# One DMA queue: all loads first, or loads that take turns with the first eight stores

## Chip, cores, metric

One Trainium2 chip, eight cores, each with its own quarter of the rows and half of the output columns; the cores exchange nothing. The metric is the device time of the slowest core, in microseconds.

## What is computed

```python
# r_feature_emb: (2048, 32, 64) float32; bilinear_W: (496, 64, 64) float32
i_idx, j_idx = jnp.triu_indices(32, k=1)      # 496 pairs of fields, i < j
v_i = feature_emb[:, i_idx, :]
v_j = feature_emb[:, j_idx, :]
proj = jnp.einsum('bpd,pde->bpe', v_i, bilinear_W)
return proj * v_j                              # (2048, 496, 64)
```

The output is four times as many bytes as the two inputs together on each core: 32.5 MB against 8.3 MB.

## The kernel before

A core has 512 rows of x in four tiles of 128 rows (`x_sb`, one load of 1 MB each, L131 to L132) and eight chunks of weights (`w_raw`, one load of about half a MB each, L134 to L135). A chunk holds the pairs of four fields. A step is one chunk with one tile: 32 steps, with the tile running fastest, so steps 0 to 3 use w0 with x0 to x3, steps 4 to 7 use w1, and so on.

In a step TensorE transposes four fields of the tile by two matmuls against an identity (`turn`, L185 to L199), ScalarE copies the result from PSUM to SBUF by three copies (L176 to L178), TensorE multiplies it with the weights in three units of one or two field halves (`products`, L201 to L214), and VectorE multiplies each PSUM result with the other field of the pair into a stage buffer (L245). One stage buffer of about 1 MB is a step's output; there are 16. SyncE stores it by one DMA (L151).

Order. Every load and store is issued by SyncE on one queue. It first issues all twelve loads, in the order w0, x0, w1, x1, x2, x3, w2 to w7 (L137 to L142). Then, for each step s, it waits until store s-2 has landed (`IN_FLIGHT = 2`, L149), until VectorE has finished the step's three units (L150), and issues store s. TensorE issues the turns of later steps behind unit 0 of the current one (L225 to L227): step 0 issues turn(1), step 1 turn(2), step 2 turn(3), step 3 turns 4 and 5, and from then on each step one turn, two steps ahead. A turn of steps 0 to 3 waits for its tile of x (L189), and TensorE does nothing else while it waits. Chunk c's products wait for w_c at step 4c (L222).

Of the kernel before, what the change touches and what calls it, by code (L numbers as in the profile page):

```python
# [10 lines left out]
def bilinear_interaction_kernel(  # L11
# [23 lines left out]
    TILES = B // ROWS  # L35
    DUOS = F // 2
    CHUNKS = DUOS // 2
# [4 lines left out]
    XT_STEPS = 5  # L42
    STAGES = 16
    IN_FLIGHT = 2
    FIRST_WS = 2
    W_COLS, CHUNK_COLS = w.shape[2], out.shape[2]

    def pairs_of(field):
        return F - 1 - field

    def chunk_fields(c):

        low, high = c, DUOS - 1 - c
        return [2 * low, 2 * low + 1, 2 * high, 2 * high + 1]
# [10 lines left out]
    def unit_of(c, k):  # L65

        low, high = c, DUOS - 1 - c
        if k == 2:
            spans = [(2 * high + 1 - half, 0, pairs_of(2 * high + 1 - half)) for half in range(2)]
        else:  # L70
            spans = []
            for half in range(2):
                n = pairs_of(2 * low + half)
                first = (n + 1) // 2
                spans.append((2 * low + half, 0, first) if k == 0 else (2 * low + half, first, n))
        return [(half, field, p, q) for half, (field, p, q) in enumerate(spans) if q > p]

    UNITS = 3

    def halves_through(half, s, k):  # L80

        return sum(half == h for b in range(s + 1) for j in range(UNITS if b < s else k + 1)
                   for h, _, _, _ in unit_of(b // TILES, j))
# [15 lines left out]
    with ExitStack() as ctx:  # L99
# [29 lines left out]
        @block.sync  # L129
        def _(sp):  # L130
            def load_x(t):  # L131
                sp.dma_start(x_sb[:, t].rearrange("b f d -> b (f d)"), x_v[t, :, :]).then_inc(x_loaded[t], 16)  # L132

            def load_w(c):  # L134
                sp.dma_start(w_raw[c][:, :], w[c, :, :]).then_inc(w_loaded[c], 16)  # L135

            for n in range(TILES):  # L137
                if n < FIRST_WS:
                    load_w(n)
                load_x(n)  # L140
            for c in range(FIRST_WS, CHUNKS):
                load_w(c)  # L142

            for s in range(STEPS):
                c, t = divmod(s, TILES)
                if s >= IN_FLIGHT:

                    f = s - IN_FLIGHT
                    sp.wait_ge(stored[f % STAGES], 16 * (f // STAGES + 1))  # L149
                sp.wait_ge(unit_done, UNITS * (s + 1))  # L150
                sp.dma_start(out_v[c, t, :, :], stage[:, s % STAGES, :]).then_inc(stored[s % STAGES], 16)  # L151


            for s in range(STEPS - STAGES, STEPS):
                sp.wait_ge(stored[s % STAGES], 16 * (s // STAGES + 1))
# [24 lines left out]
        @block.tensor  # L180
        def _(pe):

            pe.wait_ge(ident_ready, 1)

            def turn(s):  # L185

                c, t = divmod(s, TILES)
                if c == 0:
                    pe.wait_ge(x_loaded[t], 16)  # L189
                if s >= TURN_BANKS:  # L190

                    pe.wait_ge(xT_ready, s - TURN_BANKS + 1)
                fields = chunk_fields(c)
                for g in range(2):
                    first = fields[2 * g]
                    done = nc.tensor.transpose(turn_bank[s % TURN_BANKS][:, g * ROWS:(g + 1) * ROWS],  # L196
                                               x_sb[:, t, first:first + 2].rearrange("b m d -> b (m d)"),
                                               ident[:, :])
                done.then_inc(turned, 1)  # L199

            def products(s, k):  # L201

                c, number, stacked = s // TILES, UNITS * s + k, xT[s % XT_STEPS]
                if number >= SLOTS:

                    pe.wait_ge(unit_done, number - SLOTS + 1)
                g = 1 if k == 2 else 0
                for half, field, p, q in unit_of(c, k):
                    start = pairs_of(2 * c + half) if g else 0
                    nc.tensor.matmul(slot[number % SLOTS][:, half * BANK:half * BANK + (q - p) * E],  # L210
                                     stacked[half * D:(half + 1) * D, g * ROWS:(g + 1) * ROWS],
                                     w_raw[c][half * D:(half + 1) * D, (start + p) * E:(start + q) * E],
                                     start=True, stop=True,
                                     tile_position=(half * D, 0)).then_inc(products_ready[half], 1)  # L214

            turn(0)
            for s in range(STEPS):
                c, t = divmod(s, TILES)

                pe.wait_ge(xT_ready, s + 1)  # L220
                if t == 0:
                    pe.wait_ge(w_loaded[c], 16)  # L222
                for k in range(UNITS):
                    products(s, k)
                    if k == 0:  # L225
                        for ahead in turns_at[s]:
                            turn(ahead)  # L227

# [72 lines left out]
```

## Time and profile before

| | |
|---|---|
| median of 3 runs | 125.52 us (125.33 to 125.72) |
| profiled execution, device time | 125.93 us |
| its span, slowest core (core 6) | 124.2 us |
| spans of the eight cores | 121.2 to 124.2 us |
| VectorE busy | 79.2 us (64%) |
| TensorE matmuls busy | 81.9 us (66%) |
| moved by the hardware queue | 40.77 MB |

The profile's page cuts the span in 40 slices and gives each engine's busy share as a digit in tenths; under it stand the busy share of the 16 DMA engines and the GB/s that they moved. Tables of stretches give the same for stretches that are chosen, on any core. The span is 1.7 us shorter than the device time of the same execution.

### The profile page before, as it was taken

How to read it: one execution, taken by the hardware profiler on the slowest of the kernel's cores; microseconds unless marked ns; L12 is line 12 of the kernel's file. 1: busy time of each engine (PE TensorE's matmuls, PEld its weight loads, DVE VectorE, ACT ScalarE, POOL GpSimd, SP SyncE). 2: the span in 40 equal slices, each digit the busy share in tenths (PEclk: the TensorE clock that was granted, in tenths of full speed). 3: DMA queues.
4: the chain of work that ended last, by engine and by line, in shares of the span. 5: the costliest groups of instructions: out<-in, count | busy, mean ns of one | idle time of the engine just before them, and what ended most of it. 6: DMA issues, size and time to landing. Idle time of an engine off the chain costs nothing.

```text
span 124.2 us, 1362 instructions; the slowest of 8 cores (121.2 to 124.2 us)
## 1 busy us (share of the span) xinstructions
PE 81.9 (66%) x440; PEld 39.1 (32%) x440; DVE 79.2 (64%) x188; ACT 26.5 (21%) x97; POOL 0.7 (1%) x6
## 2 busy tenths in 40 slices
PE   0005799999999999999999999999983000000000
PEld 0002244544454445445544544454430000000000
DVE  0000449999999999999999999999998000000000
ACT  4002103352243224323422332242200000000000
POOL 2000000000000000000000000000000000000000
PEclk9999999999999999999999999999999555555555
DMA  2999999999896899999989999959998999999994
GB/s 36 278 300 328 338 322 309 311 353 436 338 368 240 368 384 338 348 355 333 363 307 366 358 348 338 355 212 409 343 350 325 353 345 361 348 350 348 353 368 179
DMA packets 6343, 40.85 MB, mean 329 GB/s; under 512 B 704, under 2 KB 704, under 8 KB 5824
## 3 DMA queue, kind: packets, MB, share of 16 engines
q1 hardware_dynamic: 6336, 40.77, 92.4%
q8 instruction: 3, 0.05, 0.3%
q14 instruction: 4, 0.03, 0.2%
HBM read 8.26 MB, written 32.51 MB: 328 GB/s over the span
## 4 chain that ended last, share of the span: by engine, by line
DVE 47%; PE 17%; DMA 10%; issue 2%; SPq 1%; DVEq 0%
DVE stage L245 47%; PE slot L210 14%; DMA x_sb<-x 10%; PE turn_bank L196 3%; SPq L135 1%; DVEq L99 0%; SPq L132 0%
## 5 line engine op out<-in xcount | busy, mean ns | idle before, releaser
L245 DVE TENSOR_TENSOR stage<-slot,x_sb 128x448 f32<-128x448 f32 (+12 forms) x188 | 79.2, 498 | 16.5 <-PE slot L210 16.3
L210 PE MATMUL slot<-w_raw,xT 64*128 64x448 f32 (+12 forms) x376 | 71.7, 494 | 1.9 <-ACT xT L178 0.9
L210 PEld LDWEIGHTS slot<-w_raw,xT 64*128 64x128 f32 x376 | 32.5, 190 | 26.4 <-issue 10.0
L176 ACT COPY xT<-turn_bank 128x128 f32<-128x128 f32 x32 | 8.5, 266 | 60.8 <-PE turn_bank L196 60.7
L196 PE MATMUL turn_bank<-ident,x_sb 128*128 128x128 f32 x64 | 14.3, 309 | 10.6 <-DMA x_sb<-x 10.6
L196 PEld LDWEIGHTS turn_bank<-ident,x_sb 128*128 128x128 f32 x64 | 6.6, 145 | 28.1 <-issue 23.4
L177 ACT COPY xT<-turn_bank 64x128 f32<-64x128 f32 x32 | 8.4, 263 | 0.4
L178 ACT COPY xT<-turn_bank 64x128 f32<-64x128 f32 x32 | 8.2, 258 | 0.4
L176 ACT ACT_TABLE_LOAD x1 | 1.3, 1283 | 0.7 <-PEq L286 0.7
L162 POOL TENSOR_SCALAR_AFFINE_SELECT ident<-ident 128x128 f32<-128x128 f32 x1 | 0.3, 294 | 0.2 <-POOL ident L160 0.2
L160 POOL MEMSET ident<- 128x128 f32 x1 | 0.2, 206 | 0.3 <-POOLq L286 0.3
L286 POOL MEMSET const-bfloat16-1.0<- 128x1 bf16 x1 | 0.1, 102 | 0.0
L286 POOL MEMSET const-uint8-127<- 128x1 uint8 x1 | 0.1, 102 | 0.0
L286 POOL MEMSET const-float32-0.0<- 128x1 f32 x1 | 0.1, 99 | 0.2 <-issue 0.2
L286 POOL MEMSET const-float32-1.0<- 128x1 f32 x1 | 0.1, 99 | 0.0
## 6 DMA issues: line engine op xcount, KB each, us to landing
out<-stage SPq DMA_DIRECT2D x32, 992.0 KB, 5.9
x_sb<-x SPq DMA_DIRECT2D x4, 1024.0 KB, 13.3
w_raw<-w SPq DMA_DIRECT2D x8, 496.0 KB, 20.0
```

The source lines that it names most:

```text
L135: sp.dma_start(w_raw[c][:, :], w[c, :, :]).then_inc(w_loaded[c], 16)
L160: nc.gpsimd.memset(ident[:, :], 0.0).then_inc(ident_zero, 1)
L162: nc.gpsimd.affine_select(out=ident[:, :], in_=ident[:, :], compare_op=ALU.not_equal, fill=1.0, base=0, pattern=[[-1, ROWS]], channel_mult ...
L176: nc.scalar.copy(stacked[:, 0:ROWS], turn[:, 0:ROWS])
L177: nc.scalar.copy(stacked[0:D, ROWS:2 * ROWS], turn[D:2 * D, ROWS:2 * ROWS])
L178: nc.scalar.copy(stacked[D:2 * D, ROWS:2 * ROWS], turn[0:D, ROWS:2 * ROWS]).then_inc(xT_ready, 1)
L196: done = nc.tensor.transpose(turn_bank[s % TURN_BANKS][:, g * ROWS:(g + 1) * ROWS], x_sb[:, t, first:first + 2].rearrange("b m d -> b (m d)"),
L210: nc.tensor.matmul(slot[number % SLOTS][:, half * BANK:half * BANK + (q - p) * E], stacked[half * D:(half + 1) * D, g * ROWS:(g + 1) * ROW ...
L245: done = nc.vector.tensor_tensor(stage[:, s % STAGES, a * E:(a + q - p) * E].rearrange("b (p e) -> b p e", e=E), slot[number % SLOTS][:, h ...
L286: nc = _bacc.Bacc("TRN2", target_bir_lowering=False, num_devices=1)
```

## The change

SyncE issues only x0, w0, x1 and x2 ahead of the loop over steps. x3 follows store 0, and w1 to w7 follow stores 1 to 7, one behind each. In steps 0 to 2 TensorE issues the turn of the next step behind the last unit (k = 2) instead of behind unit 0; from step 3 on it stays behind unit 0.

```diff
-    FIRST_WS = 2
@@
-            for n in range(TILES):
-                if n < FIRST_WS:
-                    load_w(n)
-                load_x(n)
-            for c in range(FIRST_WS, CHUNKS):
-                load_w(c)
+            load_x(0)
+            load_w(0)
+            load_x(1)
+            load_x(2)
@@
                 sp.dma_start(out_v[c, t, :, :], stage[:, s % STAGES, :]).then_inc(stored[s % STAGES], 16)
+
+                if s == 0:
+                    load_x(3)
+                elif s < CHUNKS:
+                    load_w(s)
@@
                 for k in range(UNITS):
                     products(s, k)
-                    if k == 0:
+
+                    if k == (UNITS - 1 if s < TILES - 1 else 0):
                         for ahead in turns_at[s]:
                             turn(ahead)
```

## Rows read from the trace of the kernel before

**Rows 1.** The page: busy time, two engines in the 40 slices, the chain by engine.

```profile
PE 81.9 (66%) x440; PEld 39.1 (32%) x440; DVE 79.2 (64%) x188; ACT 26.5 (21%) x97; POOL 0.7 (1%) x6
...
DVE  0000449999999999999999999999998000000000
...
DMA  2999999999896899999989999959998999999994
...
DVE 47%; PE 17%; DMA 10%; issue 2%; SPq 1%; DVEq 0%
```

**Rows 2.** The page: the DMA queue, and the DMA issues with their sizes.

```profile
q1 hardware_dynamic: 6336, 40.77, 92.4%
...
out<-stage SPq DMA_DIRECT2D x32, 992.0 KB, 5.9
x_sb<-x SPq DMA_DIRECT2D x4, 1024.0 KB, 13.3
w_raw<-w SPq DMA_DIRECT2D x8, 496.0 KB, 20.0
```

**Rows 3.** SyncE's three DMA lines, core 6: first and last issue, time to landing.

```profile
L132 SPq DMA_DIRECT2D x_sb<-x x4: 421/548/897, 1.2 to 3.6; - x4
...
DMA to landing us min/median/max: 8.5/13.3/17.1
...
L135 SPq DMA_DIRECT2D w_raw<-w x8: 377/681/1103, 0.7 to 7.7; - x8
...
DMA to landing us min/median/max: 4.2/20.0/22.5
...
L151 SPq DMA_DIRECT2D out<-stage x32: 332/332/348, 18.2 to 119.2; - x32
...
DMA to landing us min/median/max: 4.5/5.9/14.9
```

**Rows 4.** Stretches of core 6; the last two columns are DMA share and GB/s.

```profile
2.00:10.00 8.00, 0.20 (x1) 0.23 (x2) 0.00 (x0) 0.02 (x1) 0.00 (x0) 1.00 0.94 271
10.00:14.00 4.00, 2.53 (x6) 0.57 (x5) 0.46 (x1) 0.79 (x3) 0.00 (x0) 1.00 1.00 320
14.00:28.00 14.00, 13.64 (x62) 6.67 (x64) 11.17 (x23) 4.72 (x18) 0.00 (x0) 1.00 0.98 326
...
28.00:32.00 4.00, 4.00 (x22) 1.80 (x22) 3.92 (x11) 1.09 (x5) 0.00 (x0) 1.00 1.04 435
32.00:40.00 8.00, 7.91 (x48) 3.89 (x46) 7.92 (x20) 2.76 (x11) 0.00 (x0) 1.00 0.86 315
40.00:54.00 14.00, 14.00 (x84) 6.89 (x80) 14.00 (x36) 4.01 (x16) 0.00 (x0) 1.00 0.96 353
...
95.00:123.00 28.00, 0.00 (x0) 0.00 (x0) 0.74 (x2) 0.00 (x0) 0.00 (x0) 0.53 0.98 351
```

**Rows 5.** Stretches of the same kind, the first on core 4, the second on core 7.

```profile
29.00:32.00 3.00, 3.00 (x18) 1.22 (x14) 2.92 (x8) 0.79 (x3) 0.00 (x0) 1.00 1.01 423
...
100.00:120.00 20.00, 0.00 (x0) 0.00 (x0) 0.00 (x0) 0.00 (x0) 0.00 (x0) 0.50 0.95 339
```

**Rows 6.** Instructions of core 6 up to the first store: start us, us, instruction.

```profile
9.80 0.66 PE L196 MATMUL turn_bank<-ident,x_sb 128*128 128x128 f32 x2 [9.80 <-DMA x_sb<-x]
...
11.36 2.07 PE L210 MATMUL slot<-w_raw,xT 64*128 64x512 f32 x4 [0.90 <-ACT xT L178]
...
14.21 0.69 PE L196 MATMUL turn_bank<-ident,x_sb 128*128 128x128 f32 x2 [0.77 <-DMA x_sb<-x]
...
14.82 3.64 PE L210 MATMUL slot<-w_raw,xT 64*128 64x480 f32 x10
...
16.82 1.32 DVE L245 TENSOR_TENSOR stage<-slot,x_sb 128x480 f32<-128x480 f32 x3 [2.02 <-PE slot L210]
```

**Rows 7.** The first stretch of core 6.

```profile
0.00:2.20 2.20, 0.00 (x0) 0.00 (x0) 0.00 (x0) 1.28 (x1) 0.70 (x6) 1.00 0.03 2
```

**Rows 8.** The first transposes on core 0.

```profile
8.87 0.66 PE L196 MATMUL turn_bank<-ident,x_sb 128*128 128x128 f32 x2 [8.87 <-DMA x_sb<-x]
```

## Prediction, made before the changed kernel ran

> **What bounds the kernel now.** I read the page first [rows 1]: VectorE is busy for 79.2 us of a span of 124.2, TensorE's matmuls for 81.9, and both have stopped by the 31st of the 40 slices, while the DMA engines' digit is 9, seldom less, from the second slice to the last. So the chain of waits, which names VectorE for 47%, is not the limit of the whole: VectorE ends by 96 us (31 slices of 3.1 us), and for 28 us more only stores run. The queue table [rows 2] shows one hardware queue, 40.77 MB (8.26 read, 32.51 written), at 92.4% of 16 engines. The limit is the time that this queue needs for its bytes, plus any time in which it has none.
>
> The DMA lines of SyncE [rows 3] give the order. Twelve loads are issued between 0.7 and 7.7 us; the first store is issued at 18.2. x0 lands at 1.2 + 8.5 = 9.7 us, the last weights at 7.7 + 22.5 = 30.2, and store 0, which has the longest way, only at 18.2 + 14.9 = 33.1. Stores stand behind all loads, so reading and writing are two phases. The rates by stretch [rows 4]: 271 GB/s up to 10 us, 320 to 326 until 28 us with the engines full, then 435 GB/s while the last loads and the first two stores go out, 315 in 32 to 40 us (share 0.86: store 2 waits at L149 for store 0 until 33.1), 353 up to 54 us, and 351 in the last stretch, where nothing computes. Every core shows the burst (423 GB/s or more in 29 to 32 us) and the late level (339 to 354 in 100 to 120 us); the lowest of each of the eight stand in [rows 5].
>
> **The change, part by part.** Bytes and DMA instructions stay the same: 12 loads and 32 stores. From the sizes [rows 2] x is 1.049 MB a piece, w 0.508, a store 1.016.
>
> *Loads ahead of the first store.* They are now x0, w0, x1, x2: 3 x 1.049 + 0.508 = 3.65 MB, instead of 8.26. At the rates of before core 6 has moved 8 x 0.271 + 4 x 0.320 = 3.45 MB by 14 us, and the other 0.20 MB at 326 GB/s by 14.6 us. From then on the queue has bytes only if store 0 has been issued.
>
> *When store 0 is ready.* The swap of w0 and x0 changes the order of the same 1.56 MB; both are in by 9.7 us as x0 was. Before, the transposes began at 9.80 and the products at 11.36, after three copies [rows 6]; now x0 comes first, its transposes and copies (1.56 us) lie beside w0's transfer (0.508 MB, 1.6 to 1.9 us at 271 to 320 GB/s, so they just fit), and the products begin at about 9.75. Unit 0 takes 2.07 us. Unit 1 was kept back by turn(1), which waited for x1 until 14.21; with the moved turns it follows at once. It takes 2.0 us (14.82 to VectorE's start at 16.82) and VectorE 1.32 more. So step 0 ends 2.07 + 2.0 + 1.32 = 5.4 us after 9.75, at 15.1, and store 0 is issued there, 3 us sooner than before. Nothing moved in the first 2.2 us though the first load was issued at 0.7 [rows 3, 7], so I allow 1.4 us to the first byte: 16.5 us. Against 14.6 the queue is dry for 1.9 us. If the first byte came with the issue, it would be dry 0.5 us. On core 0 x0 landed 0.9 us sooner (8.87 against 9.80 [rows 6, 8]), so with the same loads behind it the gap there is 1.0 us. I take 1.5, between the two cores, with the ends 0.5 and 1.9; below nothing it can't go, since a queue that never runs dry gains nothing by it. Before, the loads covered this stretch: that cover is what the change gives away.
>
> *The turns of steps 1 to 3 behind the last unit.* They no longer lie beside VectorE's work: each of three steps shows transposes and copies, 1.56 us at the early pace (9.80 to 11.36 [rows 6]). Step 1's products then begin at about 15.5 and it ends 3.6 to 5.4 us later, at 19.1 to 20.9 us. Behind store 0 stand its 1.016 MB and x3, 2.06 MB, 5.9 us at 350 GB/s: the queue lasts until 22.4, store 1's bytes come by 22.3 at the latest. Stores 2 and 3 have 1.5 MB of cover each (store and weights, 4.4 us) against steps of some 3.5 us. Cost 0 while that holds; if TensorE keeps its early pace and the queue runs at 435 GB/s (2.06 MB in 4.7 us, until 21.2), 1.1 us at store 1. x3 now lands near 22.5 us, about 2 us after its place of before (3.6 + 17.1 = 20.7 [rows 3]), and w1 to w7 each one step or more ahead of need; VectorE ends near 96 us as before, 25 us ahead of the last store.
>
> *The turns of load and store.* x3, w1 to w7 and stores 0 to 7 are 1.049 + 3.556 + 8.126 = 12.73 MB. Before, they took from 14.6 us to [rows 4]: 13.4 x 0.326 = 4.37 MB by 28 us, 4 x 0.435 = 1.74 by 32, 8 x 0.315 = 2.52 by 40, and the last 4.10 MB at 353 GB/s, 11.6 us: 51.6. That is 37.0 us, 344 GB/s. How fast loads and stores go when they take turns isn't in the trace; the bounds are the 326 of loads alone and the 435 of stores beside the last loads (28 to 32 us). I take 351, the late level of stores, since that is what the memory accepts for as long as it is asked: 36.3 us. The 24 stores behind it are unchanged.
>
> Sum, against the profiled execution: + 1.5 for the dry queue, 36.3 - 37.0 = -0.7 for the mixture: +0.8, so 125.93 + 0.8 = 126.7. That execution is 0.4 over the median of the runs shown (125.52), so the median should be near 126.3. The rate at which nothing changes is 12.73 / (37.0 - 1.5) = 359 GB/s.
>
> One thing speaks against a gain. The late rows, 339 to 354 GB/s on every core, look like a ceiling; the burst, 423 or more on all eight for 3 us, passes it for a while. The Trainium skill, HBM Reference, Specifications (TRN2), gives a pair of cores about 716 GB/s, about 358 a core. The late rows agree with it and the burst doesn't. By that figure the mixture would take an estimated 35.6 us and the change would be worth +0.1 us: nothing.
>
> **The rivals.** *Reading and writing go on beside each other (faster).* In 28 to 32 us some engines still loaded while others stored, and the sum was 435 GB/s, not 326 or 350; if each store finds the memory rested after a load, as the first two did, the whole mixture could run above 359. At 397, halfway between 359 and 435, it takes 32.1 us: 1.5 + 32.1 - 37.0 = -3.4, 122.1 by the median. At 435: 29.3 us, and 1.1 for store 1: -5.1, 120.4. Against it: by 34 us stores alone are down at the late level, so the burst looks like something that fills up, and it would fill here too.
>
> *Loads suffer from stores (slower still).* One FIFO queue puts each load between two stores. If changing direction costs, the mixture falls to the 326 of the loads or under it: 39.0 us, +3.5, 129.0; at 335, 38.0 us, +2.5, 128.0. It decides below the 344 GB/s of before: there the dry queue isn't the only loss. For it: loads alone never pass 340 here; against it: the short mixed stretch shows no loss at all.
>
> *The ceiling is what counts and the gap is made good (no change).* If the mixture holds 359, the loads' shortfall of before (326 against 359 on 4.6 MB, 1.3 us) pays for the dry queue: 125.5.
>
> That the turns don't happen is excluded: SyncE works in program order.
>
> **How the numbers follow.** My forecast, the mixture at 345 to 355 GB/s with a gap of 0.5 to 1.9 us, gives 125.4 to 127.3 by the median and has 0.40; within it 0.09 lies inside 0.3% (0.38 us, about what a measurement of this kernel can tell from no change) and 0.31 above. Faster by the mixture has 0.37, loads that suffer 0.15, no change 0.08. So faster 0.37, same 0.17, slower 0.46. Signs are nearly even, because one unknown rate decides. The range leaves out the faster half of the first rival's far end (under 121.5) and what lies over 128.4.
>
> **What would show it.** The gap: a stretch between 14.5 and 16.5 us with a DMA share well under 0.9. The mixture: GB/s from there to store 7's landing, above or below 359. Store 0's issue near 15 us, x3's landing near 22.5, VectorE's end near 96. The forecast is wrong if the stretch from 17 to 50 us runs clearly above 360, or if the queue isn't dry at all ahead of store 0. A store phase behind 54 us at another rate than the 339 to 354 of the late rows would be a step that I don't foresee.

## The result

The changed kernel takes 129.25 us (median of 6 runs, 128.75 to 130.05) against 125.47 of the kernel before beside it (125.15 to 125.84): ratio 1.032, 95% interval 1.029 to 1.035. One of the six executions (128.75) fell in a slower state of one die (four cores) and is left out of the ratio. The changed kernel is slower by 3.8 us, beyond the range that was given. The profiled execution took 128.85 us with a span of 127.0 on its slowest core, core 0.

The page of the changed kernel, in 40 slices of 3.2 us: VectorE, the granted clock of TensorE in tenths, the DMA engines.

```profile
DVE  0002577016999999999999999999999800000000
PEclk9999999657999999999999999999999955555555
DMA  2999699998699999999988599999798999999994
```

VectorE's row has a hole from the eighth to the tenth slice (its digits 0, 1, 6) which [rows 1] hasn't, TensorE's clock falls there (6, 5, 7), and the DMA row dips to 6 twice among the turns, in the fifth and the eleventh slice. (Its 5 lies in the store phase, as the 5 of [rows 1] does.)

Stretches of core 0 of the changed kernel; as in [rows 4], the last two columns are DMA share and GB/s. Five of them lie inside others, to show the dips and the clock (the third column from the end).

```profile
2.00:10.00 8.00, 1.02 (x4) 0.68 (x6) 0.00 (x0) 0.81 (x4) 0.00 (x0) 1.00 0.97 263
10.00:14.00 4.00, 3.75 (x12) 1.69 (x10) 1.94 (x4) 0.22 (x1) 0.00 (x0) 1.00 0.99 330
14.00:16.00 2.00, 1.36 (x7) 0.78 (x9) 0.76 (x3) 0.57 (x3) 0.00 (x0) 1.00 0.57 238
...
14.00:18.00 4.00, 2.46 (x14) 1.39 (x14) 2.76 (x6) 1.35 (x6) 0.00 (x0) 1.00 0.84 244
18.00:28.00 10.00, 4.59 (x16) 1.84 (x16) 2.83 (x7) 0.79 (x3) 0.00 (x0) 0.77 0.95 296
...
20.00:22.00 2.00, 0.00 (x0) 0.00 (x0) 1.65 (x4) 0.00 (x0) 0.00 (x0) 1.00 0.93 176
22.00:24.00 2.00, 0.00 (x0) 0.00 (x0) 0.00 (x0) 0.00 (x0) 0.00 (x0) 0.84 0.95 384
24.00:26.00 2.00, 0.69 (x2) 0.29 (x2) 0.00 (x0) 0.78 (x3) 0.00 (x0) 0.50 1.08 329
...
28.00:32.00 4.00, 4.00 (x18) 2.10 (x16) 2.52 (x6) 1.57 (x6) 0.00 (x0) 0.72 0.88 352
30.00:34.00 4.00, 3.93 (x24) 1.90 (x20) 3.26 (x7) 1.20 (x5) 0.00 (x0) 0.97 0.66 270
...
32.00:40.00 8.00, 7.86 (x45) 3.93 (x46) 7.92 (x20) 2.53 (x10) 0.00 (x0) 1.00 0.93 303
40.00:54.00 14.00, 13.97 (x82) 6.84 (x80) 13.92 (x35) 4.55 (x18) 0.00 (x0) 1.00 1.00 333
54.00:96.00 42.00, 42.00 (x244) 20.56 (x242) 42.00 (x105) 13.37 (x51) 0.00 (x0) 1.00 0.92 342
```

The same sum as in the prediction: 8 x 0.263 + 4 x 0.330 = 3.42 MB by 14 us, then 0.98, 2.96, 1.41, 2.42 and 4.66 MB by 18, 28, 32, 40 and 54 us are 15.85, and the last 0.53 of the 16.38 MB come by 55.5 us. From 14.6 us that is 40.9 us for the 12.73 MB of the turns, where the kernel before needed 37.0. Of it the dry queue is (1 - 0.57) x 2 = 0.9 us at store 0 and (1 - 0.66) x 4 = 1.4 us at 30 to 34 us. The other 38.6 us give 330 GB/s, with shares from 0.93 to 1.00: the engines have work and go slower than stores alone (351, [rows 4]). The 37.0 us of before hold gaps too, (1 - 0.86) x 8 = 1.1 us in 32 to 40 us [rows 4]; without them its 12.73 MB ran at 355 GB/s.

SyncE's instructions on core 0 (start us, us, instruction), then TensorE's and VectorE's around the hole, with the idle time ahead of each:

```profile
14.66 0.35 SPq L148 DMA_DIRECT2D out<-stage  x1
15.05 0.43 SPq L131 DMA_DIRECT2D x_sb<-x  x1
18.38 0.34 SPq L148 DMA_DIRECT2D out<-stage  x1
...
21.74 0.34 SPq L148 DMA_DIRECT2D out<-stage  x1
...
32.13 0.34 SPq L148 DMA_DIRECT2D out<-stage  x1
...
24.47 0.69 PE L198 MATMUL turn_bank<-ident,x_sb 128*128 128x128 f32 x2 [4.51 <-DMA x_sb<-x]
26.06 2.07 PE L212 MATMUL slot<-w_raw,xT 64*128 64x512 f32 x4 [0.90 <-ACT xT L180]
...
19.16 2.48 DVE L248 TENSOR_TENSOR stage<-slot,x_sb 128x512 f32<-128x512 f32 x5 [0.81 <-PE slot L212]
28.24 1.26 DVE L248 TENSOR_TENSOR stage<-slot,x_sb 128x512 f32<-128x512 f32 x2 [6.59 <-PE slot L212]
```

Store 0 is issued at 14.66. x3, issued at 15.05, is there for TensorE only at 24.4 us; on its way, in 20 to 22 us, the core moves 176 GB/s with its DMA engines 93% busy. TensorE waited 4.5 us for it, and the granted clock, 1.00 until 22 us, is 0.84 in 22 to 24 and 0.50 (1.2 GHz) from 24 us; step 3's first unit takes 2.07 us. So store 3 goes out 10.4 us after store 2, and the queue has run empty by then.

### The profile page after: what moved, and what is told of

It is laid out like the page before. It is cut to its first block, busy times and chain, and to the rows that moved or that the text cites. A ratio compares the mean times of both kernels' runs of the same rounds, so it can differ in the third digit from the quotient of the medians.

```text
span 127.0 us, 1362 instructions; the slowest of 8 cores (123.0 to 127.0 us)
## 1 busy us (share of the span) xinstructions
PE 82.8 (65%) x440; PEld 40.3 (32%) x440; DVE 79.2 (62%) x188; ACT 26.5 (21%) x97; POOL 0.7 (1%) x6
## 4 chain that ended last, share of the span: by engine, by line
DVE 47%; PE 15%; DMA 14%; issue 2%; ACT 1%; SPq 1%; DVEq 0%
DVE stage L248 47%; PE slot L212 12%; DMA x_sb<-x 7%; DMA w_raw<-w 7%; PE turn_bank L198 3%; DVEq L98 0%; SPq L131 0%; SPq L148 0%; ACT xT L180 0%; ACT xT L178 0%; ACT xT L179 0%
## 5 line engine op out<-in xcount | busy, mean ns | idle before, releaser
L248 DVE TENSOR_TENSOR stage<-slot,x_sb 128x448 f32<-128x448 f32 (+12 forms) x188 | 79.2, 498 | 22.1 <-PE slot L212 21.9
L212 PE MATMUL slot<-w_raw,xT 64*128 64x480 f32 (+12 forms) x376 | 71.9, 497 | 5.2 <-ACT xT L180 2.7
L212 PEld LDWEIGHTS slot<-w_raw,xT 64*128 64x128 f32 x376 | 33.4, 191 | 31.7 <-ACT xT L180 13.0
L198 PEld LDWEIGHTS turn_bank<-ident,x_sb 128*128 128x128 f32 x64 | 6.9, 149 | 27.2 <-issue 22.5
## 6 DMA issues: line engine op xcount, KB each, us to landing
x_sb<-x SPq DMA_DIRECT2D x4, 1024.0 KB, 10.4
```

Source lines behind the costliest of these rows:

```text
L248: done = nc.vector.tensor_tensor(stage[:, s % STAGES, a * E:(a + q - p) * E].rearrange("b (p e) -> b p e", e=E), slot[number % SLOTS][:, h ...
```

## Experiments

Three theories. One: loads and stores that take turns move fewer bytes in a microsecond. Two: the queue runs dry, as the loads now wait for results. Three: x0 first, or the late turns of steps 1 to 3, cost by themselves. Each ratio is to the kernel before on the same chip and beside it, where that took 125.98 to 126.25 us; the chips differ, so runs of different chips are best compared by their ratios.

**Only the DMAs, in phases and in turns.** In both kernels VectorE sets one stage buffer to 1.0 and SyncE stores that each time; TensorE, ScalarE and GpSimd are left out.

```diff
                 if s >= IN_FLIGHT:
                     f = s - IN_FLIGHT
                     sp.wait_ge(stored[f % STAGES], 16 * (f // STAGES + 1))
-                sp.wait_ge(unit_done, UNITS * (s + 1))
-                sp.dma_start(out_v[c, t, :, :], stage[:, s % STAGES, :]).then_inc(stored[s % STAGES], 16)
+                if s == 0:
+                    sp.wait_ge(unit_done, 1)
+                sp.dma_start(out_v[c, t, :, :], stage[:, 0, :]).then_inc(stored[s % STAGES], 16)
```

> Only the DMAs of the kernel before, in its order and with its limit of two stores in flight; no compute (the stores write a constant that VectorE sets once), so nothing waits for results. The reference for the next run. All theories: about as before, 8.26 MB by 28.5 us and then 32.5 MB at 350 GB/s, 121.4 us of span and 123 to 125 us in all.

> Only the DMAs of the changed kernel, in its order (x0, w0, x1, x2, store 0, x3, store 1, w1 and so on), same constant, no waiting for results, so the queue can't run dry for want of a finished step. Theory one (loads and stores that take turns move fewer bytes in a microsecond): 2 to 4 us over the run with phases, and store packets of 390 ns or more between 15 and 46 us. Theory two (the queue ran dry at store 0 and at store 3): within 0.7 us of the run with phases. Theory three (x0 first and the late turns of steps 1 to 3 cost): as theory two.

Phases: 124.75 us, 0.988 (0.986 to 0.991). Turns: 126.62 us, 1.002 (1.000 to 1.004). The turns cost 1.9 us with no result to wait for: theory one, just under the 2 to 4 us that it gave, and the store packets between 15 and 46 us take 387 to 416 ns in the mean of a core, about the 390 that it gave. One stretch of each, first the phases on core 1, then the turns on core 6 (here the columns are VectorE, GpSimd, clock, share, GB/s):

```profile
40.00:54.00 14.00, 0.00 (x0) 0.00 (x0) 1.00 1.02 353
```

```profile
15.00:46.00 31.00, 0.00 (x0) 0.00 (x0) 1.00 1.01 332
```

The engines are full in both. Half of the loss is outside theory one, then: 1.9 of 3.8 us.

**One part of the change in the whole kernel.** First x3 ahead of store 0, then all weights ahead of it too:

```diff
             load_x(2)
+            load_x(3)
@@ x3 early
-                if s == 0:
-                    load_x(3)
-                elif s < CHUNKS:
+                if 0 < s < CHUNKS:
                     load_w(s)
@@ all loads first
+            for c in range(1, CHUNKS):
+                load_w(c)
@@
-                if s == 0:
-                    load_x(3)
-                elif s < CHUNKS:
-                    load_w(s)
```

> The changed kernel with x3 loaded behind x2, ahead of store 0; w1 to w7 still take turns with stores 1 to 7. Store 0 then has 1 MB more of cover and step 3 needn't wait. Theory two: both dry stretches go, 1.8 us back, 127.0 to 127.5. Theory one: x3 is 1.05 of the 4.6 MB that take turns, so 0.5 to 1 us back, 128.3 to 128.8. Theory three: 129.2.

> The changed kernel's order x0, w0, x1, x2, x3 and its late turns of steps 1 to 3, but all weights are loaded ahead of the first store as before. Theories one and two: as before, 125.2 to 125.9. Theory three: 127 or more.

All loads first: 126.00 us, 0.998 (0.995 to 1.000). With all loads first, order and late turns cost nothing; theory three falls. x3 early: 128.40 us, 1.016 (1.012 to 1.020). So the turns of w1 to w7 alone cost 2.4 us in the whole kernel (128.40 - 126.00), and x3's late place the rest. With x3 early the queue isn't dry in the stretches shown, yet slow; core 1:

```profile
14.00:16.00 2.00, 1.65 (x4) 0.88 (x6) 0.00 (x0) 0.28 (x2) 0.00 (x0) 1.00 1.00 332
15.00:30.00 15.00, 9.96 (x42) 4.79 (x38) 7.63 (x15) 3.15 (x12) 0.00 (x0) 0.92 0.99 313
```

**The changed kernel again**, for the comparison on another chip.

> The changed kernel once more, so that it stands beside the others on one chip. 1.029 to 1.035 of the kernel before, by the first comparison.

130.84 us, 1.034 (1.029 to 1.040). x3 early is better than it by 1.6% (against 1.032) to 1.9% (against 1.034): 2.0 to 2.4 us. The times in the expectation of x3 early were set against 125.47 us for the kernel before, which took 126.25 beside it. So its 128.40 only seems to fall on theory one's side: what comes back is near the 1.8 us of theory two.

**Four at a time.** Without compute, fewer changes of direction:

```diff
-                if s == 0:
-                    load_x(3)
-                elif s < CHUNKS:
-                    load_w(s)
+                if s == 3:
+                    load_x(3)
+                    for c in range(1, 4):
+                        load_w(c)
+                elif s == 7:
+                    for c in range(4, CHUNKS):
+                        load_w(c)
```

> Only the DMAs, the same twelve loads and 32 stores, no compute, but four at a time: x0, w0, x1, x2, stores 0 to 3, then x3, w1 to w3, stores 4 to 7, then w4 to w7, then the rest. The directions change four times where the turns change sixteen times. If each change of direction costs (0.1 us or more apiece), most of the 1.9 us between turns and phases is back: at most 0.6 us over phases, 0.992 of the kernel before. If it is enough that some of the reading falls between stores, however cut, it stays 1.5 to 2 us over phases, 1.000 to 1.004 of before.

129.41 us, 1.022 (1.016 to 1.028): 4.3 us over the phases by the ratios, 4.7 by the medians. Neither side of the expectation holds, and the idea of a price per change falls: fewer changes cost more. The trace shows where. First x3's issue among SyncE's instructions on core 0, then stretches of that core:

```profile
21.89 0.46 SPq L131 DMA_DIRECT2D x_sb<-x  x1
```

```profile
17.00:19.00 2.00, 0.00 (x0) 0.00 (x0) 1.00 1.02 429
20.00:23.00 3.00, 0.00 (x0) 0.00 (x0) 1.00 1.09 392
23.00:27.00 4.00, 0.00 (x0) 0.00 (x0) 1.00 0.98 169
28.00:36.00 8.00, 0.00 (x0) 0.00 (x0) 1.00 0.96 256
38.00:41.00 3.00, 0.00 (x0) 0.00 (x0) 1.00 1.00 423
```

x3 and three weights are issued from 21.9 us on, behind store 3 (issued at 21.5). About a microsecond later the stores, still ahead of them in the queue, fall to 169 GB/s, half of the late level, with every engine busy, and stay there for 4 us. The first store packets that take over 600 ns (300 while stores run at 429 GB/s) start at 22.7 to 23.3 us on the eight cores; the first packet of these loads on any core starts at 25.8 us, each core counted from its own start. So it isn't another core's running load that begins the dip. The loads that follow get 256. Stores that follow loads run at 423 to 429.

**One load behind stores.** The cost by itself: phases, but w7 is issued behind store 10.

```diff
-            for c in range(FIRST_WS, CHUNKS):
+            for c in range(FIRST_WS, CHUNKS - 1):
                 load_w(c)
@@
                 sp.dma_start(out_v[c, t, :, :], stage[:, 0, :]).then_inc(stored[s % STAGES], 16)
+                if s == 10:
+                    load_w(CHUNKS - 1)
```

> Only the DMAs, no compute, in the order of the kernel before, but the last weights (w7, half a MB) are taken out of the loads at the start and issued right behind store 10: one load behind stores in the whole run. In the run with four at a time the stores ran at 170 to 180 GB/s for some 4 us as soon as loads stood behind them. If a load that stands behind stores halves their rate while it waits, this run shows one such dip after store 10's issue (store packets of 500 ns or more), and takes 1.0 to 2.5 us more than the phases. If only bytes read among stores cost, in proportion, it is a seventh of the 1.9 us of the turns: 0.3 us, and no dip.

125.42 us, 0.994 (0.991 to 0.997), 0.7 us over the phases, by the ratios and by the medians: between the two expectations in time, while the dip is there. w7's issue among SyncE's instructions on core 6, then stretches of that core:

```profile
55.74 0.43 SPq L135 DMA_DIRECT2D w_raw<-w  x1
```

```profile
52.00:55.00 3.00, 0.00 (x0) 0.00 (x0) 1.00 0.88 339
56.50:59.00 2.50, 0.00 (x0) 0.00 (x0) 1.00 1.11 197
61.00:64.00 3.00, 0.00 (x0) 0.00 (x0) 1.00 1.03 430
```

In the whole run after 30 us there is one load. The rate falls right behind its issue to 197, and is 430 when the load is through. Here too the first slow store packets (55.5 to 56.9 us on the eight cores) come before any core's first packet of w7 (58.5 us). The dip is partly paid back by this burst: 2.5 us at 154 GB/s under 351 are 0.39 MB, 3 us at 79 over it give 0.24 MB back; what is left is 0.4 us at 351 GB/s, beside the 0.7 measured.

**Loads on a queue of their own.** x3 and w1 to w7 from ScalarE, with the same waits; SyncE keeps the first four loads and the stores:

```diff
+        @block.scalar
+        def _(act):
+            act.wait_ge(unit_done, 1)
+            act.dma_start(x_sb[:, 3].rearrange("b f d -> b (f d)"), x_v[3, :, :]).then_inc(x_loaded[3], 16)
+            for s in range(1, CHUNKS):
+                if s >= IN_FLIGHT:
+                    act.wait_ge(stored[s - IN_FLIGHT], 16)
+                act.dma_start(w_raw[s][:, :], w[s, :, :]).then_inc(w_loaded[s], 16)
```

> Only the DMAs, no compute, turns as in the changed kernel and with the same waits, but x3 and w1 to w7 are issued by ScalarE on its own queue, so no load stands behind a store in a queue. If the cost comes from a load that stands behind a store in the same queue, it is within 0.7 us of the phases (0.988 to 0.994 of before). If it comes from reading and writing at the same time, it is as the turns on one queue or worse (1.002 or more).

127.16 us, 1.006 (1.001 to 1.011): as the turns on one queue, or worse. The place in one queue isn't the cause; reading and writing in the same stretch is what both kernels share. 322 GB/s with full engines, core 0:

```profile
20.00:46.00 26.00, 0.00 (x0) 0.00 (x0) 1.00 1.01 322
```

The Trainium skill, DMA: Bandwidth & Descriptors, section Issuing engines are not separate DMA queues, says that DMAs of several issuing engines run on the same 16 DMA engines and interleave, and that a second issuer saves only issue time. This run agrees with it.

**Without the partner.** The DMAs in phases and in turns on four cores:

```diff
-    r = _run(nc, inputs, core_ids=list(range(CORES)))
+    r = _run(nc, inputs[::2], core_ids=[0, 2, 4, 6])
```

> The DMAs of the kernel before without compute, launched on four cores, numbers 0, 2, 4 and 6, so that a core's partner on the same memory is idle (what the other four would write is filled with copies). The reference for the next run. If the late level of 351 GB/s is a share of a memory that two cores use, the stores run near 427 GB/s and it takes 40.77 MB / 0.42 plus 4, about 100 us; if it is the core's own, 124.

> The DMAs of the changed kernel without compute on the same four cores. If turns cost in a core's own queue or engines, it is still 1 to 2 us over the run with phases on four cores. If they cost in the memory that two cores share, the two are within 0.5 us.

124.85 us (0.987, 0.980 to 0.994) and 126.22 us (1.000, 0.997 to 1.004): nearly the same as on eight cores, 1.4 us apart. The profile lists the cores as 0 to 3 of one die, so whether any partner was idle isn't known, and nothing on shared memory follows. The run on one core, four at a time, is free of that doubt:

```diff
-    r = _run(nc, inputs, core_ids=list(range(CORES)))
+    r = _run(nc, inputs[:1], core_ids=[0])
```

> The DMAs four at a time (x0, w0, x1, x2, stores 0 to 3, x3, w1 to w3, stores 4 to 7, w4 to w7, the other stores) on core 0 alone, all other cores idle; what they would write is filled with copies. If the dips arise where two cores share a memory, they are gone or the rate in them doubles, and 40.77 MB go at 400 GB/s or more, near 102 us. If they arise in the core's own queue, stores still fall under 220 GB/s for 2 us or more when loads are issued behind them.

106.13 us. Stretches of the only core:

```profile
20.00:22.00 2.00, 0.00 (x0) 0.00 (x0) 1.00 1.07 357
23.00:26.00 3.00, 0.00 (x0) 0.00 (x0) 1.00 0.98 409
...
50.00:90.00 40.00, 0.00 (x0) 0.00 (x0) 1.00 1.01 425
```

Alone, stores run at 425 for 40 us, and the dip at store 3 is down to 357, twice the 169 of eight cores. So both the late level of 351 and the depth of the dips belong to something that the cores share; that it is the memory, no run shows by itself. The Trainium skill, HBM Reference, section Specifications (TRN2), says the same of the level: a core that streams alone measures about 425 GB/s, with both of a pair each gets about 358. The trace agrees with both numbers (425, and 351 to 353).

**More stores in flight.** All loads first, and:

```diff
-    IN_FLIGHT = 2
+    IN_FLIGHT = 3
```

> A whole kernel: all loads ahead of the stores in the order x0, w0, x1, x2, x3, w1 to w7, the late turns of the changed kernel, and three stores in flight instead of two. In the kernels with compute the DMA share is 0.85 to 0.96 while VectorE runs, without compute 0.99; if the two-store limit causes these gaps, three fill them, and it takes 0.988 to 0.994 of before. If the gaps have another cause or cost nothing since the memory is the limit, 0.996 to 1.000.

127.37 us, 1.009 (1.006 to 1.012), where two in flight gave 0.998. Both sides of the expectation miss: the gaps in the DMA share of the kernels with compute aren't worth filling (in 54 to 96 us a share of 0.98 against 0.92, but 346 against 345 GB/s). Cores drift apart with three, in the lines of the spans for cores 0 and 1:

```profile
core 0: 125.6 us, clock 0.879
core 1: 121.7 us, clock 0.893
```

**What x3 costs where.** Without compute, x3 early against the turns, and in the whole kernel x3 just ahead of store 0:

```diff
@@ x3 early, without compute
             load_x(2)
+            load_x(3)
@@ x3 just ahead of store 0, whole kernel
                 sp.wait_ge(unit_done, UNITS * (s + 1))
+                if s == 0:
+                    load_x(3)
                 sp.dma_start(out_v[c, t, :, :], stage[:, s % STAGES, :]).then_inc(stored[s % STAGES], 16)
@@ both
-                if s == 0:
-                    load_x(3)
-                elif s < CHUNKS:
+                if 0 < s < CHUNKS:
                     load_w(s)
```

> Only the DMAs, no compute: x0, w0, x1, x2, x3, then w1 to w7 in turns with stores 1 to 7. Against the turns without compute it takes x3's place behind store 0 away and nothing else (no queue runs dry for results there). If x3's reading behind a store is what cost 1.9% in the whole kernel, it is 1.5 us or more below the next run. If the dry queue or the late step 3 cost it, x3 is one of eight loads in turn and the difference is 0 to 0.6 us.

> Only the DMAs of the changed kernel, no compute, once more, as the reference for the run with x3 early on the same chip. 1.000 to 1.006 of the kernel before.

> The changed kernel with x3 issued just ahead of store 0 instead of just behind it, at the same moment (both wait for step 0). The queue still runs dry before that moment, but x3 lands some 3 us sooner and stands behind no store, so step 3 isn't late. If the dry queue at store 0 is what costs, it stays at 1.028 or more of the kernel before. If x3 behind a store and the late step 3 are what costs, most of the 1.9% comes back: 1.015 to 1.022.

Without compute: 127.09 us (1.007, 1.004 to 1.011) against 126.61 (1.005, 1.002 to 1.008). x3's place behind a store is worth nothing by itself. Seven loads in turn thus cost 1.9% over the phases without compute (1.007 against 0.988), as in the whole kernel (1.016 against 0.998, 1.8%). x3 just ahead of store 0: 131.39 us, 1.042 (1.037 to 1.048), no better than the changed kernel, though it has no dip behind 30 us. Its queue is dry once, for longer; core 0:

```profile
14.00:18.00 4.00, 3.10 (x16) 1.65 (x13) 2.40 (x6) 0.79 (x3) 0.00 (x0) 1.00 0.21 86
15.50:18.00 2.50, 1.94 (x10) 1.12 (x10) 1.17 (x4) 0.50 (x2) 0.00 (x0) 1.00 0.01 3
...
28.00:36.00 8.00, 5.77 (x24) 2.46 (x22) 3.18 (x8) 1.77 (x7) 0.00 (x0) 0.77 1.01 342
```

This fits a dry queue that is paid at about its length wherever it stands. The changed kernel has 2.3 us of it in two pieces on core 0 and is 2.0 to 2.4 us slower than x3 early, which has next to none on core 1. Here it is (1 - 0.21) x 4 = 3.2 us in one piece on core 0, and 2.7% (1.042 against 1.016), 3.4 us, are lost. The piece at store 3 wasn't tried alone.

That holds for the slowest core, which sets the time. In the changed kernel, run again, the slowest core is on average 4.5 us longer than the slowest of before and the mean core 3.2; with x3 early the two are 2.1 and 1.9. So about half of what the late x3 costs is unevenness: the slowest cores end later while the fastest ends at 123.7 us on average, against 124.3 with x3 early.

## Why the prediction was wrong

- *The bound.* Right: the one queue decides. VectorE ends by 102 us (32 slices of 3.2) instead of the 96 that were forecast, still more than 20 us ahead of the end, and nothing of that is seen in the time.
- *When store 0 is ready.* 15.1 us forecast, 14.66 on core 0 and 13.4 to 15.0 on the eight. *The dry queue there:* 1.5 us with ends of 0.5 and 1.9; 0.9 us on core 0, inside the ends.
- *The turns of steps 1 to 3 behind the last unit, "Cost 0 while that holds".* This step missed. Stores 2 and 3 were thought to have 4.4 us of cover each against steps of 3.5. x3 came at 24.4 us, not 22.5, with the core at 176 GB/s on its way, TensorE's clock fell while it waited, and store 3 followed store 2 by 10.4 us: 1.4 us dry that no term had.
- *The turns of load and store.* The step that decided. 36.3 us at 351 GB/s were taken, as the late level was read as what the memory accepts of any kind; 38.6 us at 330 were measured on core 0 besides the dry queue. The term is +1.6 us where -0.7 stood. As the 37.0 us of before hold 1.1 us of gaps, which the prediction counted as rate, the turns cost about 38.6 - 35.9 = 2.7 us like for like, and the dry queue 2.3 - 1.1 = 1.2 more than before. The experiments give the turns 1.9 us (eight loads) to 2.4 (seven) without compute and 2.4 us with it for w1 to w7.
- The sum on core 0 is thus 0.9 + 1.4 + 1.6 = +3.9 against +0.8. Of it about 1 us comes back later, for the profiled execution is 2.9 us over that of before. The medians are 3.8 apart.
- *The range of the forecast.* Its low end doesn't follow from its terms: 355 GB/s with a gap of 0.5 us gives 0.5 + 35.9 - 37.0 = -0.6, so 124.9 by the median and not 125.4.
- *The rivals.* The second one, loads that suffer from stores, was the right one, with 129.0 us at 326 GB/s and a chance of 0.15. Its reason was only half right: a price for changing direction would make four at a time cheaper, and that was the slowest. That its 129.0 came so near is in part luck: it has neither the dry stretch at store 3 (1.4 us) nor the 1 us that comes back later. The first rival rested on the 435 GB/s of [rows 4], and its observation holds: stores behind loads run at 423 to 430 in the runs read for it. What neither the rows nor the rival had was the other order, loads behind stores, of which the kernel before has not one. The short mixed stretch, read as "no loss at all", showed one direction of two.
- *The ceiling.* The Trainium skill, HBM Reference, section Specifications (TRN2), gives about 358 GB/s a core. Long stretches of stores agree with it (351 to 353), bursts of 3 us pass it (423 to 430), and the turns came out 28 under it. The level of stores alone was used as the rate of a mixture.

What stays open: why stores fall to about half of their level while loads that haven't started stand behind them, and how much of the late x3 belongs to each of the two dry pieces.

## What to carry to other kernels

A kernel whose one limit is the DMA queue gains nothing from bringing results forward, and it loses what the queue stands empty: count the bytes that are issued ahead of the first result against the time of that result. Where several cores stream at once and share what limits them, as here (351 to 353 GB/s each against 425 alone), keep reading and writing apart, loads first and stores behind them; on this chip that order got 423 GB/s or more for some 3 us at the change, while loads behind stores halved the stores. Neither larger turns nor a second queue got that back.

## Unexpected of the hardware

- A load that is issued behind stores slows the stores ahead of it: from 339 to 197 GB/s for 2.5 us with one load of half a MB, to 169 for 4 us with four loads. The fall begins before a packet of these loads has started on any core. On a core alone the dip ends at 357.
- Stores right behind loads run at 423 to 430 GB/s for about 3 us with eight cores at work, and later at 351 to 353; a core alone holds 425 for 40 us.
- Three stores in flight were 1.1% slower than two (1.009 and 0.998 of the kernel before), with the DMA share nearer to 1.
- Gaps that come from waiting for results cost about their length in the time of the slowest core (2.0 to 2.4 us for 2.3 us of gaps on core 0, 3.4 for 3.2); the gaps between stores in the kernels with compute (a share of 0.92 in 54 to 96 us) gave nothing back when three stores were in flight.
